# FFN weights turned on TensorE as ternary signs, and two row passes of the message loop moved to GpSimd

### Which function is being tuned?

```python
xn = layernorm(x)
msg = segment_sum(xn[src], dst); neigh = msg / max(deg, 1)        # 20,000 edges
h = leaky_relu(xn @ W_self + neigh @ W_neigh + b, 0.01)
g = h / max(norm(h, axis=1), 1e-12)
x = x + g + linear_attention(xn; w_qkv, w_proj, b_proj)
# FFN weights in groups of 128 inputs: scale = mean|w| + 1e-5
wq = clip(round(w / scale), -1, 1) * scale
xf = layernorm(x)
out = x + (silu(xf @ wq_gate.T) * (xf @ wq_up.T)) @ wq_down.T     # 512 -> 1408 -> 512
```

### What was edited?

The weight units are read in their own layout, without the host's transposed copy, so the scale of a group lies on the partition of its row. ScalarE multiplies by the inverse scale and rounds in one activation for each of the four groups of a unit, takes the sign into a bf16 tile, and TensorE turns it by four matmuls against a bf16 identity; ScalarE copies the result out of PSUM for the spill. The DMA round trip of the inverse scales and GpSimd's scaling go. For the first eight row blocks, GpSimd adds the bias to the scaled messages (before: ScalarE put it into the PSUM bank ahead of the product, or VectorE added it for the first two) and writes the normalised rows of the second layer norm, which VectorE wrote. Three load buffers stand in place of two. The core of the diff:

```diff
-        raw_f = at("raw_f", [P, 2, KC, P], F32, C0)
-        rinv_bc = [at(f"rinv_bc{n}", [P, KC, P], F32, at_) for n, at_ in enumerate((C0 + 4096, C1 + 2048))]
+        raw_f = at("raw_f", [P, 3, KC, P], F32, C0)
         tb_w = at("tb_w", [P, 2, 2, KC, P], BF16, C0)
         tb_d = at("tb_d", [P, 2, KC, P], BF16, C0 + 4096)
-        t_out = at("t_out", [P, 2, KC, P], BF16, C1)
-        rinvT = at("rinvT", [P, 2, P], F32, C1)
+        t_nat = at("t_nat", [P, 2, KC, P], BF16, C1)
+        t_out = at("t_out", [P, 2, KC, P], BF16, C1 + 2048)
...
-        SCALED_FIRST = NT - 2
-        BIASED = range(2, SCALED_FIRST)
+        POOL_NORMS = NT - 2
         MIX_FIRST = 4
-        MIX_UNITS = NT - MIX_FIRST
-        P_UNITS = 11
+        MIX_SLOTS = [0] * MIX_FIRST + [1, 1, 1, 1, 2, 2]
+        MIX_UNITS = sum(MIX_SLOTS)
+        P_UNITS = NT - 1
         LOOP_UNITS = MIX_UNITS + P_UNITS
+        FREE_BANK = 3
+
+        def weight_bank(u):
+            return T_BANK + u % 2 if u < LOOP_UNITS - 1 else FREE_BANK
+
+        def mix_slots(i):
+            return range(sum(MIX_SLOTS[:i]), sum(MIX_SLOTS[:i + 1]))
...
+        def normed_rows(eng, d):
+            r = ROWS[d]
+            s = d % 2
+            eng.wait_ge(rs2_ready, d + 1)
+            if d >= 2:
+                eng.wait_ge(t2_done, d - 1)
+            eng.tensor_scalar(xn[0:r, s], x_sb[0:r, d, :], mv2[0:r, s, 0:1], col[0:r, 10 + s:11 + s],
+                              ALU.subtract, ALU.mult).then_inc(xn2_ready if d < POOL_NORMS else xn2_last_ready, 1)
...
-            sp.wait_ge(rinv_copied, 2)
-            sp.dma_start(rinv_rows[0:P, :], rinvT[:, 0, :]).then_inc(rinv_out, 16)
-            sp.dma_start(rinv_rows[P:, :], rinvT[0:UNITS_W * KC - P, 1, :]).then_inc(rinv_out, 16)
-            sp.wait_ge(rinv_out, 32)
...
             def load_raw(u):
-                if u >= 2:
-                    sp.wait_ge(tq_ready, u - 1)
-                sp.dma_start(raw_f[:, u % 2], ffn_T[u].rearrange("p (k n) -> p k n", k=KC)).then_inc(f_in[u % 2], 16)
-                if u >= 2:
-                    sp.wait_ge(scaled_f, u - 1)
-                sp.dma_start(rinv_bc[u % 2][:, :, :], rinv_rows[KC * u:KC * (u + 1), :].partition_broadcast(P)).then_inc(rinv_in[u % 2], 16)
+                if u >= 3:
+                    sp.wait_ge(tn_ready, u - 2)
+                sp.dma_start(raw_f[:, u % 3], ffn_weight(u)).then_inc(f_in[u % 3], 16)
 
             def spill(u):
                 sp.wait_ge(tq_ready, u + 1)
                 home = t_gu[u // 2, u % 2] if u < 2 * FT else t_dn[u - 2 * FT]
                 sp.dma_start(home, t_out[:, u % 2].rearrange("p k n -> p (k n)")).then_inc(spilled[u % 2], 16)
 
-            for u in range(2):
+            for u in range(3):
                 load_raw(u)
-            for u in range(UNITS_W):
-                spill(u)
-                if u + 2 < UNITS_W:
-                    load_raw(u + 2)
+            for u in range(UNITS_W + 2):
+                if u + 3 < UNITS_W:
+                    load_raw(u + 3)
+                if u >= 2:
+                    spill(u - 2)
...
-            def scale_raw(u):
-                if u >= UNITS_W:
-                    return
-                pool.wait_ge(f_in[u % 2], 16 * (u // 2 + 1))
-                pool.wait_ge(rinv_in[u % 2], 16 * (u // 2 + 1))
-                pool.tensor_tensor(raw_f[:, u % 2], raw_f[:, u % 2], rinv_bc[u % 2][:, :, :], ALU.mult).then_inc(scaled_f, 1)
-
-            for u in range(UNITS_W):
-                scale_raw(u)
+            pool.wait_ge(b_in, 16)
+            for s in range(1, NT):
+                d = s - 1
+                r = ROWS[d]
+                if d < POOL_NORMS:
+                    pool.wait_ge(g_read, d + 1)
+                    pool.tensor_tensor(kf[0:r, d % 2], kf[0:r, d % 2], b_bc[0:r, :], ALU.add).then_inc(t_ready, 1)
+                if 0 <= s - 2 < POOL_NORMS:
+                    normed_rows(pool, s - 2)
...
             def rounded(u):
-                act.wait_ge(scaled_f, u + 1)
-                act.activation(raw_f[:, u % 2], raw_f[:, u % 2], ACT.Identity, bias=round_c[:, 0:1]).then_inc(qr_ready, 1)
+                if u >= UNITS_W:
+                    return
+                act.wait_ge(f_in[u % 3], 16 * (u // 3 + 1))
+                for c in range(KC):
+                    last = act.activation(raw_f[:, u % 3, c, :], raw_f[:, u % 3, c, :], ACT.Identity,
+                                          bias=round_c[:, 0:1], scale=rinv[:, KC * u + c:KC * u + c + 1])
+                last.then_inc(qr_ready, 1)
 
             def ternary(u):
                 act.wait_ge(qr_ready, u + 1)
                 if u >= 2:
+                    act.wait_ge(ft_done, u - 1)
+                act.activation(t_nat[:, u % 2], raw_f[:, u % 3], ACT.Sign, bias=round_c[:, 1:2]).then_inc(tn_ready, 1)
+
+            def turned(u):
+                if u < 0:
+                    return
+                act.wait_ge(ft_done, u + 1)
+                if u >= 2:
                     act.wait_ge(spilled[u % 2], 16 * (u // 2))
-                act.activation(t_out[:, u % 2], raw_f[:, u % 2], ACT.Sign, bias=round_c[:, 1:2]).then_inc(tq_ready, 1)
-
-            def quantised(u):
+                act.activation(t_out[:, u % 2], ps[:, weight_bank(u), :].rearrange("p (k n) -> p k n", k=KC), ACT.Copy
+                               ).then_inc(tq_ready, 1)
+
+            def weight_slot(n):
+                turned(n - 2)
+                ternary(n)
+                rounded(n + 2)
+
+            act.wait_ge(rinv_ready, 1)
+            for u in range(2):
                 rounded(u)
-                ternary(u)
-
-            for u in range(MIX_UNITS):
-                quantised(u)
-                if u + MIX_FIRST in MIX_WINDOWS:
-                    counts_out(MIX_WINDOWS[u + MIX_FIRST])
+            for i in range(MIX_FIRST, NT):
+                for n in mix_slots(i):
+                    weight_slot(n)
...
-            def biased_bank(d):
-                if d == BIASED[0]:
-                    act.wait_ge(b_in, 16)
-                act.wait_ge(s_ready, d - 1)
-                act.activation(ps[:, S_BANK + d % 2, :], b_bc[:, :], ACT.Copy).then_inc(bias_set, 1)
...
-                if s < SCALED_FIRST:
-                    rounded(LOOP_UNITS + 2 * s)
+                if s <= POOL_NORMS:
+                    turned(LOOP_UNITS + 2 * s - 2)
+                if s < POOL_NORMS:
+                    ternary(LOOP_UNITS + 2 * s)
                 for w in beside[-2:-1]:
                     counts_out(w)
                 if s >= 1:
                     norm_of(s - 1)
-                if s < SCALED_FIRST:
-                    ternary(LOOP_UNITS + 2 * s)
+                if s < POOL_NORMS:
+                    rounded(LOOP_UNITS + 2 * s + 2)
+                if s <= POOL_NORMS:
+                    turned(LOOP_UNITS + 2 * s - 1)
+                if s < POOL_NORMS:
+                    ternary(LOOP_UNITS + 2 * s + 1)
                 for w in beside[-1:]:
                     counts_out(w)
                 if s >= 2:
                     normed_high_T(s - 2)
-                if s < SCALED_FIRST:
-                    rounded(LOOP_UNITS + 2 * s + 1)
                 if s >= 1:
                     std2(s - 1)
-                if s + 1 in BIASED:
-                    biased_bank(s + 1)
-                if s < SCALED_FIRST:
+                if s < POOL_NORMS:
                     scaled_messages(s)
-                    ternary(LOOP_UNITS + 2 * s + 1)
+                    rounded(LOOP_UNITS + 2 * s + 3)
...
-                    dve.wait_ge(g_read, d + 1)
-                    if d not in BIASED:
-                        dve.wait_ge(b_in, 16)
-                        step(dve.tensor_tensor(kf[0:r, s], kf[0:r, s], b_bc[0:r, :], ALU.add))
+                    dve.wait_ge(t_ready, d + 1)
                     dve.tensor_tensor(kf[0:r, s], ps[0:r, S_BANK + d % 2, :], kf[0:r, s], ALU.add).then_inc(s_ready, 1)
...
-                dve.wait_ge(rs2_ready, d + 1)
-                if d >= 2:
-                    dve.wait_ge(t2_done, d - 1)
-                dve.tensor_scalar(xn[0:r, s], x_sb[0:r, d, :], mv2[0:r, s, 0:1], col[0:r, 10 + s:11 + s],
-                                  ALU.subtract, ALU.mult).then_inc(xn2_ready, 1)
...
+            def weight_T(u):
+                if u < 0:
+                    return
+                if u == 0:
+                    pe.wait_ge(ident_set, 1)
+                pe.wait_ge(tn_ready, u + 1)
+                if u < 2:
+                    pe.wait_ge(yl_ready, NT - 1 + u)
+                elif u < LOOP_UNITS - 1:
+                    pe.wait_ge(tq_ready, u - 1)
+                else:
+                    pe.wait_ge(tq_ready, u)
+                for k in range(KC):
+                    last = pe.matmul(ps[:, weight_bank(u), k * P:(k + 1) * P], t_nat[:, u % 2, k, :], ident16[:, :],
+                                     start=True, stop=True, skip_group_check=True)
```

(86 more changed lines are left out.)

### Where does the old version spend its time?

One profiled execution on the slowest core, in us unless ns is written; L12 is line 12 of the kernel. 1 busy time (PEld: TensorE's weight loads), 2 busy tenths in 40 slices (PEclk: granted clock), 3 DMA queues, 4 the chain that ended last, 5 costly groups with the idle time before them and its releaser, 6 DMA issues.

```text
span 511.9 us, 9244 instructions
## 1 busy us (share of the span) xinstructions
PE 465.3 (91%) x2618; PEld 388.8 (76%) x2618; DVE 424.2 (83%) x967; ACT 282.8 (55%) x653; POOL 223.2 (44%) x205
## 2 busy tenths in 40 slices
PE   3999999998969788879988988999999999999994
PEld 2788787798827456648777767887899999999984
DVE  5858643666894699979888889879999999999996
ACT  5386466324103234554645545437777778877772
POOL 3229202600512213323123212101799999999994
PEclk9999999999987899998999998999999999999998
DMA  8956440200323414454343333111111100010005
GB/s 307 378 186 207 123 123 2 82 7 2 102 53 121 135 47 148 130 152 147 105 115 104 104 105 107 63 61 41 42 33 31 32 24 19 22 33 10 3 2 200
DMA packets 34704, 47.44 MB, mean 93 GB/s; under 512 B 2898, under 2 KB 18294, under 8 KB 34648
## 3 DMA queue, kind: packets, MB, share of 16 engines
q1 hardware_dynamic: 34376, 46.42, 28.5%
q10 hardware_dynamic: 272, 0.36, 0.2%
HBM read 39.81 MB, written 6.95 MB: 91 GB/s over the span
## 4 chain that ended last, share of the span: by engine, by line
PE 61%; DVE 21%; issue 8%; DVEq 4%; ACT 4%; DMA 1%; SPq 0%
PE ps L1309 22%; PE ps L1562 19%; PE ps L1578 10%; DVE key_hot L1079 6%; PE ps L1408 3%; PE ps L1495 3%; DVE lo_hot L1075 3%; PE ps L1325 1%; DVEq L1075 1%; PE ps L1299 1%; DMA raw_w<-in_L_mix_w_qkv 1%; DVEq L1079 1%; DVE stats L890 1%; PE ps L1396 1%; DVE x_sb L1194 1%
## 5 line engine op out<-in xcount | busy, mean ns | idle before, releaser
L561 POOL TENSOR_TENSOR raw_f<-raw_f,rinv_bc 128x512 f32<-128x512 f32 x33 | 44.5, 1351 | 146.3 <-DMA rinv_bc<-inverse_scale_rows 146.3
L1562 PE MATMUL ps<-xnT_h,t_w 128*128 128x384 f32 (+2 forms) x264 | 94.2, 357 | 1.2 <-DVE gate_s L1237 0.9
L1562 PE MATMUL ps<-xnT_l,t_w 128*128 128x384 f32 (+2 forms) x264 | 92.8, 352 | 0.0
L1309 PE MATMUL ps<-w_h,xnT_h 128*128 128x512 f32 (+1 forms) x160 | 69.1, 432 | 14.8 <-ACT ps L750 10.0
L1079 DVE TENSOR_SCALAR key_hot<-iota,edge 125x320 f16<-125x320 f16 x244 | 78.3, 361 | 0.1
L586 POOL TENSOR_TENSOR accT<-down_s,accT 128x512 f32<-128x512 f32 (+2 forms) x62 | 68.2, 1102 | 9.9 <-ACT down_s L810 8.9
L1075 DVE TENSOR_TENSOR lo_hot<-iota,edge 125x256 f16<-125x256 f16 x122 | 56.7, 465 | 11.8 <-issue 9.7
L1309 PE MATMUL ps<-w_l,xnT_h 128*128 128x512 f32 (+1 forms) x160 | 66.1, 413 | 0.0
L1309 PE MATMUL ps<-w_h,xnT_l 128*128 128x512 f32 (+1 forms) x160 | 65.3, 408 | 0.0
L1237 DVE SCALAR_TENSOR_TENSOR gate_s<-ps,sc,gate_s 128x512 f32<-128x512 f32 (+2 forms) x99 | 63.6, 643 | 1.1 <-ACT gate_s L810 0.5
L1237 DVE SCALAR_TENSOR_TENSOR up_s<-ps,sc,up_s 128x512 f32<-128x512 f32 (+2 forms) x99 | 63.5, 641 | 0.0
(11 more groups left out here) (168 smaller groups left out, 1012.2 us busy)
## 6 DMA issues: line engine op xcount, KB each, us to landing
raw_f<-ffn_transposed SPq DMA_DIRECT2D x33, 256.0 KB, 3.0
rinv_bc<-inverse_scale_rows SPq DMA_DIRECT2D x33, 256.0 KB, 3.5
piece<-in_L_ffn_w_gate SPq DMA_DIRECT2D x11, 256.0 KB, 3.6
piece<-in_L_ffn_w_up SPq DMA_DIRECT2D x11, 256.0 KB, 3.2
piece<-in_L_ffn_w_down SPq DMA_DIRECT2D x11, 256.0 KB, 3.4
ternary_gate_up<-t_out SPq DMA_DIRECT2D x22, 128.0 KB, 1.7
tb_w<-ternary_gate_up SPq DMA_DIRECT2D x11, 256.0 KB, 2.9
raw_w<-in_L_mix_w_qkv SPq DMA_DIRECT2D x8, 256.0 KB, 5.6
```

The lines of the kernel that those rows point to most:

```text
L561: pool.tensor_tensor(raw_f[:, u % 2], raw_f[:, u % 2], rinv_bc[u % 2][:, :, :], ALU.mult).then_inc(scaled_f, 1)
L1309: last = pe.matmul(out_, lhs(ql), rhs(qr), start=(n == 0 and not onto), stop=(n == 3 * len(pairs) - 1), skip_group_check=onto)
L1562: last = pe.matmul(group_rows(t, slot), t_w[:, j % 3, part, n, :], xnT[q][:, n, c0:c1], start=(q == 0), stop=(q == 1))
```

### How fast was the old version?

| | us |
|---|---|
| median of 3 runs | 516.08 (511.57 to 517.14) |
| profiled execution, its own time | 513.87 |
| span of the profile | 511.9 |
| busy TensorE, VectorE, ScalarE, GpSimd | 465.3, 424.2, 282.8, 223.2 |
| mix and neighbour loops | about 137 to 224 |
| message loop | about 224 to 346 |
| FFN | about 346 to 512 |

### What was expected?

VectorE was taken to set the pace in the message loop. Savings of 3.5 us (normalising pass), 1 us (bias adds) and 4 us (collisions), about 8 us, gave 508 us, range 500 to 518.

### What happened to the run time?

The kernel now needs 2.9% less time.

| | before | after |
|---|---|---|
| median, us | 516.61 (511.57 to 517.79, 4 runs) | 500.62 (500.16 to 501.97, 4 runs) |
| span of the profile, us | 511.9 | 498.6 |
| VectorE busy, us | 424.2 | 401.7 |
| ScalarE busy, us | 282.8 | 323.5 |
| GpSimd busy, us | 223.2 | 207.3 |

The ratio is 0.9709, 95% interval 0.9652 to 0.9767. In the two profiles the kernel lost 13.3 us, and the starts of TensorE's products in the timelines of its engine tell in which stage. (A stage runs from its first product to the first of the next one; the message loop to its tenth product with `W_self`.)

What follows compares the result with a forecast made beforehand.

Steps and rivals of the forecast that it cites:

- 4 us of collisions between GpSimd and VectorE: Some three collisions at the message loop's start and a few in attention and neighbour loops, about 1 us each: 4 us saved.
- 4.5 us of passes taken off VectorE in the message loop: Message loop: normalising pass leaves VectorE for six or so row blocks, 3.5 us; two bias adds, about 1 us.
- nothing for the new transposes: TensorE's four matmuls, about 0.8 us an iteration: hidden in message loop by 10.0 us of waits, about balanced in neighbour loop.
- The way to the other side that I named: ScalarE's in-order queue delays eight message blocks 1.5 us each (12 us), neighbour loop 2 us: about 522 us; slower 0.12.

### Why the time came out at the low end of the forecast

The forecast was 508 us, minus 8 by three terms: 4 us of collisions between GpSimd and VectorE, 4.5 us of passes taken off VectorE in the message loop, nothing for the new transposes. The median fell by 16 us. The time lies in the range given, 500 to 518 us, at its edge, and that is in part luck, since errors cancelled. The mechanism of the first term is the main cause; its size and the other two terms were wrong, in opposite directions: the first gave more than I counted, the other two less.

**The main cause: GpSimd's 33 scalings held up VectorE, which paced the loops.** With the scaling cut to two columns and nothing else changed, the old kernel took 492.83 us against 514.5 us unchanged on the same chip. VectorE's comparisons and its activation pass, unchanged in number, lost 24.8 us of busy time, 0.75 us for each scaling. With a pass of full size put back beside the short scaling, one that ScalarE did not wait for, the kernel rose to 509.21 us (515.09 unchanged on that chip), so 15.8 of the 21.7 us were back: most of the cost lies in the pass running beside VectorE, not in ScalarE waiting for its result. And the weight part of the change alone, with no GpSimd pass in the message loop, gave 499.32 us, the same ratio to before (0.9709) as the whole change; VectorE's comparisons and activation pass are at 115.3 us there, as with the short scaling (140.1 before).

How it works: comparisons and the pass with both inputs in SBUF stretch while GpSimd runs (1.10 us on average for the activation pass with the scalings, 0.69 without), while a sum with one input in PSUM stays at 0.69 us in both. The Trainium skill, "SBUF — State Buffer", section "Who interferes with whom", says that a VectorE instruction in a two-port mode, or with two SBUF inputs against a GpSimd instruction that reads SBUF, and the GpSimd instruction exclude each other for their whole length. The trace agrees for the scaling: 1.54 us for two comparisons beside a pass of 1.34, 0.51 just ahead of it. For the normalising pass on GpSimd it does not, and the measurement decides: beside a pass recorded at 2.23 us a pair of comparisons took 0.86 us, and the two-input comparison after it 0.41, as long as one alone.

```profile
279.12 0.51 DVE L1079 TENSOR_SCALAR key_hot<-iota,edge 125x320 f16<-125x320 f16 x2
```

**The size of the collisions, put at 4 us, was the step that failed most.** I let a few of those ahead of the message loop lie on the path. With only the scaling cut, the mix and neighbour loops, which hold 17 of the 33 scalings, took 11.0 us less, and the message loop 9.1 us less. In the message loop I took the number to stay the same, two scalings going and two passes coming, and counted nothing; for the comparisons that held. VectorE's key comparisons in the kernel before, and below in the changed one, the first line from 137 us to the message loop, the second in that loop:

```profile
L1079 DVE TENSOR_SCALAR key_hot<-iota,edge 125x320 f16<-125x320 f16 x128 | 43.7, 381 | 0.1
L1079 DVE TENSOR_SCALAR key_hot<-iota,edge 125x320 f16<-125x320 f16 x108 | 32.6, 342 | 0.0
```

```profile
L1097 DVE TENSOR_SCALAR key_hot<-iota,edge 125x320 f16<-125x320 f16 x132 | 33.6, 296 | 0.1
L1097 DVE TENSOR_SCALAR key_hot<-iota,edge 125x320 f16<-125x320 f16 x104 | 31.7, 346 | 0.1
```

Over mix, neighbour and message loop VectorE's three groups went from 140.1 to 65.2 + 52.9 + 5.6 = 123.7 us with the change, so 16.4 us of collisions went. The groups of the changed kernel over the same stretch:

```profile
L1097 DVE TENSOR_SCALAR key_hot<-iota,edge 125x320 f16<-125x320 f16 x236 | 65.2, 318 | 0.2
L1093 DVE TENSOR_TENSOR lo_hot<-iota,edge 125x256 f16<-125x256 f16 x118 | 52.9, 449 | 20.3 <-issue 10.4 <-PE ps L1419 9.5
...
L1199 DVE SCALAR_TENSOR_TENSOR kf<-kf 128x512 f32<-128x512 f32 x8 | 5.6, 704 | 0.3
```

The activation pass, which the scaling hit again and again (1.10 us on average), is at 0.70 us: it comes behind the bias add on the same rows, and GpSimd's new passes fall elsewhere. Not all of this is time of the kernel: VectorE's idle time rose, with 9.5 us of waits for TensorE.

In mix and neighbour loops the change gave 5.8 us. Seventeen GpSimd passes put back there, of 1.13 us each and waited for by nobody in these loops, took 3.7 us of it back and lengthened VectorE's comparisons by 9.3 us.

**The passes moved to GpSimd, put at 4.5 us, gave nothing.** The whole change and its weight part alone have the same ratio to before. The pass of 0.55 us on VectorE takes 2.2 us on GpSimd, and the bias add of 1.3 us stretches a pair of comparisons by 1 us. One at a time they do have a price: with the bias add on GpSimd, the kernel took 503.76 us with the normalising pass on VectorE and 500.62 us with it on GpSimd; with that pass on VectorE, 503.76 us with the bias add on GpSimd and 499.32 us with the old bias fill. VectorE's busy time goes the same way. Eight bias adds on GpSimd held up its comparisons and activation pass by 5.3 us (120.6 us, against 115.3 with no GpSimd pass) and took two adds, 1.4 us, off it. Eight normalising passes on GpSimd held them up by 3.1 us more (123.7), and took 5.9 us off VectorE. I had counted what the moved passes take off VectorE and not what they cost it.

**The transposes, put at nothing, were not free.** With the scaling cut and the rest of the old weight path kept, the kernel took 492.83 us; with the new weight path and no GpSimd pass in the message loop it took 499.32 on the same chip, so the new path costs 6.5 us. Of the 21.7 us that cutting the scaling had gained, 15.2 are left. The old message loop had 10.0 us of waits for the bias fill that were to hide the transposes. But half of these waits came from VectorE's delay: with the short scaling they were 5.2 us, as the waits in the message loop of that run show. (I had counted these 10.0 us, and 9.2 us in which VectorE waited for nothing but its own issue, up to 350 us and set them against a stretch that ended at 315; within it they were 8.1 and 7.3.)

```profile
DVE lo_hot L1075 <- PE ps L1408: 5.5, 11, 1.3
PE ps L1309 <- ACT ps L750: 5.2, 5, 1.2
```

With the change TensorE is busy 95.96 of 100 us in the loop. The way to the other side that I named was ScalarE's queue, with a copy out that TensorE awaits behind a rounding in four pieces. The four pieces are not what takes most of it: with one activation in their place, which leaves out three of four scales, the kernel took 500.13 us. The waits for the copies out, 4.0 us in the message loop, were left as they were by it. The likely taker is TensorE's own time, 0.39 us for a unit with gaps of issue beside it: in the message loop its matmuls waited 3.8 us for ScalarE with the new weight path alone and 5.2 with the short scaling, though the loop took 3.7 us more (100.4 against 96.7). That is argued from the traces, since no run left the matmuls or the waits out.

**What else went along.** In the loop of before, the granted clock was 0.95 on average, and three of the ten products with `W_self` took 4.6 us where 3.0 is usual, as the clock fell from 2.4 to 1.2 GHz for a time. The last of them is on the chain that ended last, 4.61 us there, and the product that answers to it in the changed kernel has 2.88:

```profile
315.93 4.61 PE ps L1309 x12
```

```profile
303.73 2.88 PE ps L1321 x12
```

TensorE waits less after the change and the loop's clock is 0.99. This goes with the collisions: with the short scaling the loop's clock was 0.99 too and no product after the first took over 3.1 us, and with the pass of full size put back beside it the clock was 0.95 again, with three products of 4.5 to 4.6 us. How many of the 16 us this is was not separated.

### What carries over to other kernels?

Ask of each GpSimd pass which VectorE instructions run beside it, and sum the busy time of unchanged VectorE groups with and without it: the mean of the comparisons, 363 against 297 ns, showed a cost of over 20 us that no list of waits holds, since VectorE counts as busy while it is held up. Cutting the suspected pass to two columns prices it in one run, together with what waited for it. A pass moved to GpSimd brings such a cost along, so its price is what it takes off VectorE less what it holds up. And slack in an engine that comes from the bottleneck that is taken away can't hide new work: here half of TensorE's 10.0 us of waits went with the collisions.

### What did the runs show of the hardware that I had not expected?

- GpSimd took 2.23 us on average for subtract and multiply by two columns over 128x512 f32, and 1.33 us for an add of two tiles of that size; VectorE took 0.55 us for the first, undisturbed.
- Rounding with a scale from a column, in four activations of 128x128, has a mean of 484 ns each, where one of 128x512 took 717 ns without such a scale and 808 ns with it; all 33 units cost ScalarE 54.1 us in place of 23.7.
- A GpSimd multiplication of 128x512 f32 with both inputs the same tile took 1.13 us on average, against 1.35 for two different tiles, both beside VectorE's work.
- The GpSimd pass that took longest held VectorE up least: about 0.4 us for a subtract and multiply of 2.23 us (3.1 us for eight), against 0.7 us for a bias add of 1.33 us (5.3 us for eight).
